# Four copies of each slot code for the one-hot compares, and a second expert product whose stationary operand is the activations

## The diff under test

The code of each token and expert is stored four times side by side, and the compare reads it in runs of four. The order of the overflow slots becomes (four quarters, two halves of 16). `expert_out` takes the hidden activations of the 128 chunk slots as the stationary operand and `w2` as the moving one, so that its result already lies slots by features; the copy to `yT` and the transposes are gone. The overflow slots go another way: GpSimd copies the hidden activations of an expert's 16 overflow slots into a zeroed tile `hid_over` of 32 columns per expert and FF chunk, and two batches of 16 small products (`overflow_out`, one after the fifth second product and its scatter, one after the eighth) write them to four groups of 32 partitions of one PSUM bank. The four output sums share two banks in place of four. The branch for more than 144 tokens in an expert is as it was, and isn't taken with these inputs.

```diff
...
     HR_BANK = [[3, 2] if e == 1 else [6, 1] for e in range(E)]
-    YT_BANK = 7
-    YS_BANK = [2] * (SC - 1) + [6]
-    SUM_BANK = [0, 4, 5, 3]
+    YS_BANK = [7, 2] * (E // 2) + [3]
+    SUM_BANK = [0, 0, 4, 4]
+    SUM_COL = [0, 1, 0, 1]
+    OVER = CAP - CHUNK
+    QUAD = 4
+    RUN = 4
...
-    def last_expert(k):
...
-        return min(k, E - 1)
...
         code0 = sb("code0", [128, S, E])
-        code = sb("code", [128, S, E], BF16)
+        code = sb("code", [128, S, E, RUN], BF16)
         most = sb("most", [128, 1], I32)
         slot_no = sb("slot_no", [128, CHUNK], BF16)
-        over_no = sb("over_no", [128, CAP - CHUNK, E], BF16)
+        over_no = sb("over_no", [128, E, OVER], BF16)
         take = sb("take", [128, S, SLOTS], BF16)
...
         xg = sb("xg", [128, E, CAP])
-        yT = sb("yT", [128, CAP, E])
+        hid_over = sb("hid_over", [128, E, FC, 2 * OVER])
         ys = sb("ys", [128, 3, D])
...
         score_done exp_done probT_ps probT_done wqkv_ps wqkv_done bqkv_ps bqkv_done turn_ps turn_done xnT_ps xnT_done
-        qkv_ps scd_done expd_done oT_ps oT_done xn_done xn3_hi xn3_rest xn3_mid yT_ps hr_ps hr_done scatter_done
+        qkv_ps scd_done expd_done oT_ps oT_done xn_done xn3_hi xn3_rest xn3_mid over_zeroed over_done hr_ps hr_done scatter_done
         ys_done ys_hi ys_rest ys_mid xg_ps xg_act y_ps h_ps h_done warm_done picked_zeroed owner_done stats_done
...
         x1_done qk_done sc0_done sc_done scm_done exps_done pn_done pv_done pv2_done gates_ps gates_read so_ps
-        x2_done xn3_lo slot_gate_done xg_done yT_done ys_ps ys_lo sum_ps""".split()
+        x2_done xn3_lo slot_gate_done xg_done ys_ps ys_lo sum_ps""".split()
         s = {n: sem(n) for n in names}
...
                    allow_small_or_imprecise_dtypes=True).then_inc(s["slot_done"], 1)
-            g.iota(over_no[:], pattern=[[1, CAP - CHUNK], [0, E]], base=CHUNK, channel_multiplier=0,
+            g.iota(over_no[:], pattern=[[0, E], [1, OVER]], base=CHUNK, channel_multiplier=0,
                    allow_small_or_imprecise_dtypes=True).then_inc(s["slot_done"], 1)
...
+            g.memset(hid_over[:], 0.0).then_inc(s["over_zeroed"], 1)
             g.memset(tor[:], 0.0).then_inc(s["tor_zeroed"], 1)
...
+            pool.wait_ge(s["most_done"], 1)
+            fullest = pool.alloc_register("fullest_for_pool")
+            pool.reg_load(fullest, most[0:1, 0:1])
+            with pool.If_lt(fullest, LIMIT + 1):
+                pool.wait_ge(s["over_zeroed"], 1)
+                for e in range(E):
+                    half_of = e // QUAD * OVER
+                    pool.wait_ge(s["hr_done"], 2 * (e + 1))
+                    g.tensor_copy(hid_over[:, e, :, half_of:half_of + OVER], hidr[:, e % 2, :, CHUNK:CAP]).then_inc(s["over_done"], 1)
+            with pool.Else():
+                pool.wait_ge(s["x2b_done"], 1)
...
                     if e >= 2:
-                        act.wait_ge(s["yT_ps"], e - 1)
+                        act.wait_ge(s["ys_ps"], e - 1)
+                        act.wait_ge(s["over_done"], e - 1)
                     act.wait_ge(s["hr_ps"], 2 * e + c + 1)
...
             dve.wait_ge(s["ident_done"], 1)
-            v.tensor_reduce(owner[:], ident[:].rearrange("p (n e) -> p e n", e=E), AX.X, ALU.add).then_inc(s["owner_done"], 1)
+            v.tensor_reduce(owner[:].rearrange("p (h j) -> p h j", j=QUAD),
+                            ident[:].rearrange("p (j h n) -> p h j n", j=QUAD, n=OVER), AX.X, ALU.add).then_inc(s["owner_done"], 1)
...
             dve.wait_ge(s["code_done"], 1)
-            v.tensor_scalar(code[:], code0[:], CODE, None, ALU.add).then_inc(s["code_done"], 1)
+            v.tensor_scalar(code[:], code0[:].rearrange("p t (e o) -> p t e o", o=1).to_broadcast([128, S, E, RUN]),
+                            CODE, None, ALU.add).then_inc(s["code_done"], 1)
...
                 dve.wait_ge(s["code_done"], 2)
-                v.tensor_tensor(take[:, t, 0:MAIN].rearrange("p (e n) -> p e n", e=E),
-                                slot_no[:].rearrange("p (o n) -> p o n", o=1).to_broadcast([128, E, CHUNK]),
-                                code[:, t].rearrange("p (e o) -> p e o", o=1).to_broadcast([128, E, CHUNK]),
+                v.tensor_tensor(take[:, t, 0:MAIN].rearrange("p (e n m) -> p e n m", e=E, m=RUN),
+                                slot_no[:].rearrange("p (o n m) -> p o n m", o=1, m=RUN).to_broadcast([128, E, CHUNK // RUN, RUN]),
+                                code[:, t].rearrange("p e (o m) -> p e o m", o=1).to_broadcast([128, E, CHUNK // RUN, RUN]),
                                 ALU.is_equal).then_inc(s["take_done"], 1)
-                v.tensor_tensor(take[:, t, MAIN:SLOTS].rearrange("p (n e) -> p n e", e=E), over_no[:],
-                                code[:, t:t + 1].to_broadcast([128, CAP - CHUNK, E]), ALU.is_equal).then_inc(s["take_done"], 1)
+                v.tensor_tensor(take[:, t, MAIN:SLOTS].rearrange("p (j h n) -> p h j n", j=QUAD, n=OVER),
+                                over_no[:].rearrange("p (h j) n -> p h j n", j=QUAD),
+                                code[:, t, :, 0:1].rearrange("p (h j) o -> p h j o", j=QUAD).to_broadcast([128, E // QUAD, QUAD, OVER]),
+                                ALU.is_equal).then_inc(s["take_done"], 1)
...
                 dve.wait_ge(s["xg_ps"], 1)
-                v.tensor_copy(xg[:, :, CHUNK:CAP], bank[GATHER_BANK[0]][:, 0:SLOTS - MAIN].rearrange("p (n e) -> p e n", e=E))\
+                v.tensor_copy(xg[:, :, CHUNK:CAP].rearrange("p (h j) n -> p h j n", j=QUAD),
+                              bank[GATHER_BANK[0]][:, 0:SLOTS - MAIN].rearrange("p (j h n) -> p h j n", j=QUAD, n=OVER))\
                     .then_inc(s["xg_done"], 1)
...
-                def by_feature(e):
-                    dve.wait_ge(s["yT_ps"], e + 1)
-                    v.tensor_copy(yT[:, :, e], bank[YT_BANK][:, 0:CAP]).then_inc(s["yT_done"], 1)
...
                 for e in range(E - 1):
-                    by_feature(e)
-                    if e < E - 2:
-                        for step in steps:
-                            step(e)
...
-                gated(SC - 3)
-                gated_rest(SC - 3)
-                by_feature(E - 1)
-                gated_low(SC - 3)
+                    for step in steps:
+                        step(e)
                 for step in steps:
...
                 for t in range(S):
-                    dve.wait_ge(s["sum_ps"], t + 1)
-                    v.tensor_tensor(res[:, t], bank[SUM_BANK[t]][:, 0:D], x2b[:, t], ALU.add).then_inc(s["res_done"], 1)
+                    dve.wait_ge(s["sum_ps"], t // 2 + 1)
+                    v.tensor_tensor(res[:, t], bank[SUM_BANK[t]][:, SUM_COL[t] * D:(SUM_COL[t] + 1) * D], x2b[:, t], ALU.add)\
+                        .then_inc(s["res_done"], 1)
             with dve.Else():
...
                     pe.wait_ge(s["hr_done"], 2 * (e + 1))
-                    if e:
-                        pe.wait_ge(s["yT_done"], e)
+                    if e >= 2:
+                        pe.wait_ge(s["ys_done"], e - 1)
                     for c in range(FC):
-                        last = mm(bank[YT_BANK][:, 0:CAP], w2_sb[:, e, c], hidr[:, e % 2, c], start=(c == 0), stop=(c == FC - 1))
-                    last.then_inc(s["yT_ps"], 1)
...
-                def by_slot(k):
-                    pe.wait_ge(s["yT_done"], last_expert(k) + 1)
-                    if k == 0:
-                        pe.wait_ge(s["hr_done"], 2 * 2)
-                    if 0 < k < SC - 1:
-                        pe.wait_ge(s["ys_done"], k)
-                    y = yT[:, 0:CHUNK, k] if k < E else yT[:, CHUNK:CAP].rearrange("p n e -> p (n e)")
-                    tr(bank[YS_BANK[k]][:, 0:D], y, ident[:]).then_inc(s["ys_ps"], 1)
+                        last = mm(bank[YS_BANK[e]][:, 0:D], hidr[:, e % 2, c, 0:CHUNK], w2_sb[:, e, c], start=(c == 0), stop=(c == FC - 1))
+                    last.then_inc(s["ys_ps"], 1)
...
+                def overflow_out(h):
+                    pe.wait_ge(s["over_done"], QUAD * (h + 1))
+                    for c in range(FC):
+                        for j in range(QUAD):
+                            e = h * QUAD + j
+                            last = mm(bank[YS_BANK[E]][2 * OVER * j:2 * OVER * (j + 1), 0:D], hid_over[:, e, c], w2_sb[:, e, c],
+                                      start=(h == 0 and c == 0), stop=(h == 1 and c == FC - 1))
+                    if h:
+                        last.then_inc(s["ys_ps"], 1)
...
                     for t in range(S):
-                        last = mm(bank[SUM_BANK[t]][:, 0:D], takeT[:, k, t * B:(t + 1) * B], ys3[:, k % 3, part],
-                                  start=(k == 0 and part == 0), stop=(k == SC - 1 and part == 2))
-                        if k == SC - 1 and part == 2:
+                        last = mm(bank[SUM_BANK[t]][:, SUM_COL[t] * D:(SUM_COL[t] + 1) * D], takeT[:, k, t * B:(t + 1) * B], ys3[:, k % 3, part],
```

(8 more changed lines are left out.)

## The computation

```python
def ffn(x, scores, expert_weights, expert_indices, w1, w2, bias):
    # x 4 x 128 x 128 (T = 512 tokens), E = 8 experts, FF = 512, top_k = 2
    xf = x.reshape(-1, hs)
    flat_idx = expert_indices.reshape(-1)
    flat_w = expert_weights.reshape(-1)
    order = argsort(flat_idx)
    tok = order // top_k
    xs = xf[tok]
    h = gelu(ragged_dot(xs, w1, tokens_per_expert))
    ys = ragged_dot(h, w2, tokens_per_expert) * flat_w[order][:, None]
    return zeros_like(xf).at[tok].add(ys).reshape(sl, bs, hs) + bias
```

## The kernel as it stood

| | before |
|---|---|
| median of 3 runs | 78.52 us (78.0 to 78.98) |
| the profiled execution's own time | 78.27 us |
| its span in the profile | 76.2 us |
| TensorE busy | 64.1 us (84%) |
| VectorE busy | 50.6 us (66%) |
| ScalarE busy | 33.6 us (44%) |
| GpSimd busy | 17.6 us (23%) |
| shares of the chain that ended last | TensorE 41%, VectorE 36%, DMA 6%, GpSimd 5%, issue 4%, ScalarE 3% |

### Its profile

One profiled execution on the slowest core, in us unless ns is written; L12 is line 12 of the kernel. 1 busy time (PEld: TensorE's weight loads), 2 busy tenths in 40 slices (PEclk: granted clock), 3 DMA queues, 4 the chain that ended last, 5 costly groups with the idle time before them and its releaser, 6 DMA issues.

```text
span 76.2 us, 1444 instructions
## 1 busy us (share of the span) xinstructions
PE 64.1 (84%) x482; PEld 46.0 (60%) x482; DVE 50.6 (66%) x184; ACT 33.6 (44%) x98; POOL 17.6 (23%) x52
## 2 busy tenths in 40 slices
PE   5978799999976699088889998969999999997900
PEld 1133486847531357057852456969999999996700
DVE  1235999999989999999998745045445445357640
ACT  3324339883336294461234485614614515513500
POOL 5405998522460006000045242000000000000000
PEclk9999999999999999857999999999999999999999
DMA  0999999994000000000000000000000000000013
GB/s 5 187 346 298 381 258 409 419 417 181 9 0 0 0 0 4 0 0 0 0 0 9 0 0 0 0 0 0 0 4 9 0 0 0 0 0 0 9 58 97
DMA packets 3627, 5.90 MB, mean 77 GB/s; under 512 B 673, under 2 KB 2338, under 8 KB 3618
## 3 DMA queue, kind: packets, MB, share of 16 engines
q1 hardware_dynamic: 3474, 5.52, 20.8%
q10 hardware_dynamic: 144, 0.26, 2.0%
HBM read 5.52 MB, written 0.26 MB: 76 GB/s over the span
## 4 chain that ended last, share of the span: by engine, by line
PE 41%; DVE 36%; DMA 6%; POOL 5%; issue 4%; ACT 3%; DVEq 0%; ACTq 0%; POOLq 0%
PE bank L986 11%; PE bank L997 9%; PE bank L1015 8%; PE bank L956 6%; DMA x_sb<-in_x 6%; DVE pv L643 3%; DVE take L513 3%; PE bank L1007 3%; PE bank L820 2%; DVE qk L563 2%; DVE sc L569 2%; DVE xn L554 2%; POOL rstd L312 2%; DVE stats L542 2%; POOL rstd L266 2%
## 5 line engine op out<-in xcount | busy, mean ns | idle before, releaser
L986 PE MATMUL bank<-xg,w_sb 128*128 128x144 f32 x64 | 9.4, 292 | 0.3 <-DVE xg L714 0.3
L997 PE MATMUL bank<-hid,w_sb 128*128 128x144 f32 x64 | 9.2, 286 | 0.0
L986 PEld LDWEIGHTS bank<-xg,w_sb 128*128 128x128 f32 x64 | 8.3, 191 | 0.7 <-issue 0.7
L997 PEld LDWEIGHTS bank<-hid,w_sb 128*128 128x128 f32 x64 | 8.4, 191 | 0.0
L420 ACT ACTIVATE ys<-ys 128x128 bf16<-128x128 f32 x9 | 2.7, 309 | 12.6 <-DVE ys L724 12.6
L1015 PE MATMUL bank<-ys,takeT 128*128 128x128 bf16 x108 | 7.6, 219 | 0.1
L1015 PEld LDWEIGHTS bank<-ys,takeT 128*128 128x128 bf16 x108 | 6.6, 98 | 0.6 <-ACT ys L420 0.2
L875 PE MATMUL bank<-ident_b,take 128*128 128x128 bf16 x36 | 3.9, 230 | 3.5 <-ACT takeT L372 2.1
L956 PE MATMUL bank<-take,xn 128*128 128x512 bf16 (+1 forms) x36 | 6.3, 327 | 0.4 <-ACT xn L400 0.2
L413 ACT ACTIVATE hid<-bank 128x288 f32<-128x288 f32 x16 | 6.4, 398 | 0.6 <-PE bank L986 0.4
L720 DVE COPY yT<-bank 128x144 f32<-128x144 f32 x8 | 3.4, 419 | 4.7 <-PE bank L997 4.7
(11 more groups left out here) (133 smaller groups left out, 127.9 us busy)
## 6 DMA issues: line engine op xcount, KB each, us to landing
w_sb<-in_w SPq DMA_DIRECT2D x8, 512.0 KB, 8.0
ws_sb<-in_w_self SPq DMA_DIRECT2D x1, 320.0 KB, 4.9
wc_sb<-in_w_cross ACTq DMA_DIRECT2D x1, 256.0 KB, 3.5
x_sb<-in_x SPq DMA_DIRECT2D x1, 256.0 KB, 4.2
ctx_sb<-in_ctxT SPq DMA_DIRECT2D x1, 256.0 KB, 4.6
out<-acc SPq DMA_DIRECT2D x2, 128.0 KB, 2.2
row_sb<-in_rows SPq DMA_DIRECT2D x1, 192.0 KB, 3.3
idx_sb<-in_exp_idx SPq DMA_DIRECT2D x1, 4.0 KB, 4.3
```

The source lines that it names most:

```text
L986: last = mm(bank[HR_BANK[e][c // 2]][:, c % 2 * CAP:(c % 2 + 1) * CAP], w1_sb[:, e, c * 128:(c + 1) * 128], xg[:, e], start=True, stop=True)
L997: last = mm(bank[YT_BANK][:, 0:CAP], w2_sb[:, e, c], hidr[:, e % 2, c], start=(c == 0), stop=(c == FC - 1))
```

## On the chip

Run time went down by 4.9%.

The changed kernel takes 74.50 us (median of 4 runs, 74.12 to 74.85) against 78.26 us of the kernel before: ratio 0.951, 95% interval 0.942 to 0.960. The profiled execution took 74.12 us, with a span of 72.3 us where before it was 76.2 us.

The account below looks back on a forecast made before the run. VectorE was taken to set the pace from 20.5 to 36.9 us, TensorE from 46.5 us on. Savings of 1.5 + 4.0 less 2.6 us added gave 2.9 us saved: 75.6 us, range 73.6 to 77.9.

Parts of the forecast that it names:

- Both named sources: VectorE's one-hot compares from 20.5 to 36.9 us, and TensorE's fixed round per expert from 46.5 us on.
- Compares: VectorE's one-hot compares: three go from 1.14 to 0.6 us, saving about 1.6 us, 1.5 after the wider code write.
- wider code write: VectorE's write of the repeated codes: gives back 0.1 us of the compares' saving.
- The third compare counted: VectorE compare running while GpSimd's last rstd takes 1.49 us; counted with the two on the chain of waits.
- Round and transposes: Expert stage on TensorE: 0.33 us per round, 2.3 over seven, plus about 1.7 us more; 4.0 us saved together.
- the ends of the stage: Wait for first yT copy (0.43 us and gaps), and at the end a copy and two transposes: about 1.7 us saved.
- Padded products: 32 small added products in two batches on TensorE: 2.6 us added, between 1.7 (parallel) and 7.0 (one after another).
- partial overlap: Guess that the padded products' four output quarters run partly in parallel, costing 2.6 us; no row shows which.
- GpSimd should keep up: GpSimd's eight copies in the expert stage should keep pace, since it is otherwise idle there.
- The strongest way to the other side: Padded products strictly one after another and compares at old pace: 3.0 us added, 81.5 us; slower had chance 0.08.

## Afterwards

### Why the prediction was right, and where its terms were off

The forecast was 75.6 us, in a range of 73.6 to 77.9, with 2.9 us saved; measured were 74.50 us and 3.76 us saved. Both named sources were there, at about the forecast size. In the profiles the added products cost 0.5 us less than allowed for and the compares gave 0.2 us more, which is most of what the saving has above the forecast. Luck has a part in the figure: the profiled execution escaped a loss that the forecast had not seen (GpSimd's clearing, below); it was the quickest of four, and the other three, 0.35 to 0.73 us longer, have no trace. Timed again beside other kernels, the same kernel saved 2.85 us (78.09 to 75.24).

**Main cause.** TensorE's fixed round per expert lost its transpose and a ninth of the columns of its second product (2.92 to 2.60 us), and VectorE's one-hot compares, two of which stand on the chain, went from 1.22 to 0.69 us. Each half alone gives its share: with only the expert stage changed, the stretch from the first expert product to the first output add is 24.13 us and not 26.00, as in the complete change (24.13); with only the codes changed, the stretch from the first statistics to the first expert product is 39.71 us and not 41.42 (complete change 39.69), and the kernel takes 76.46 us. Together 1.87 + 1.73 = 3.60 us. Of the 3.9 us between the two profiled spans another 0.43 us belong to the load of `x`, which happened to land earlier, and 0.13 us were lost after the last scatter.

**Compares: 1.5 us forecast, 1.73 measured.** The forecast took two elements at a time and 0.6 us per compare; the trace has 0.69 us, 0.60 on the chain. That a pair is enough is shown by a run with the codes stored only twice: 688 ns, the same. The Trainium skill, "VectorE: DVE Perf Modes", section "Mode 2×_1P", says that two packed bf16 values go through at a time when they are adjacent in memory; 1.22 to 0.69 us, and the equal 0.69 us with two copies, agree. The two compares on the chain gave 2 x 0.54 us, less 2 x 0.07 us for the overflow compares, which grew from 0.13 to 0.20 us each on the chain and which the forecast had not counted. The 0.1 us that it gave back for the wider code write was not seen: with the codes alone the write took 1.05 us where it took 1.01, and in both it ended about 0.1 us after an add of GpSimd that ran beside it.

**The third compare counted, as forecast.** The forecast counted a compare off the chain too, because GpSimd's last rstd of the norm (a reciprocal square root of one element) ran long beside it. It gave 0.53 us: the rstd went from 1.49 to 0.96 us, because in both kernels it ended 0.40 us after the compare. The first compare, 8 us earlier, the forecast left out; the last rstd started 15.56 us after the first statistics before and 15.30 after (15.32 with the codes alone changed), 0.26 us more.

**Round and transposes: 4.0 us forecast, about 4.1 measured.** The forecast took 0.33 us off each of seven rounds and 1.7 us off the ends of the stage. The expert stage became 1.87 us shorter although 2.06 us of padded products came in and the first product behind a batch took 1.18 instead of 1.04 us: 1.87 + 2.06 + 0.14 = 4.07 us. The second product takes 0.89 us, forecast 0.87.

**Padded products: 2.6 us forecast, 2.06 measured (1.01 and 1.05 a batch).** These are the small products of the overflow slots, 32 columns wide, that write four quarters of one output. The bounds of the forecast, from 1.7 us (four quarters in parallel) to 7.0 (one after another), held; the step that was off is the guess of "partial overlap". They overlap nearly fully: in the trace four instructions start within 20 ns of each other, and the next four 109 ns after them, so that a batch comes to 32 ns per instruction, against 111 ns in the second product. Order does it: with all products of one output quarter issued before the next quarter a batch takes 2.39 us, the expert stage 26.85 us, and the kernel 77.54 us, which is most of the gain gone (0.7 us of it lies ahead of the expert stage, from the clearing below). The Trainium skill, "TensorE: Matmul & The Clock Gate", section "Measured speedup vs the span model", gives a speedup of 2.38 times for three column tiles with 512 columns of moving data. Here four tiles with 128 columns take 32 ns per instruction where one that has only its own quarter beside it takes 109, which is 3.4 times.

**What the forecast missed: GpSimd's clearing of the padded tile.** It said that GpSimd should keep up in the expert stage, and its eight copies of the overflow activations do (0.24 us each, off the chain). But it put the clearing of the tile that they are copied into at nothing. That 0.96 us operation, early in the kernel, holds VectorE's write of the codes when it follows GpSimd's add: 1.83 us for a write that takes 0.23 us alone, and 0.66 us on the way to the last rstd. In the profile of the result the two missed each other, since the load that GpSimd's add needs came late; in the profiles of three other runs with the changed expert stage they met, and the last rstd started 15.95 to 16.00 us after the first statistics. With the clearing moved to where GpSimd idles the write was held by the add alone, the rstd started after 15.29 us, and the kernel took 73.89 us (0.947 of the kernel before, 0.943 to 0.950). How much of that time is the clearing's the times alone don't show, since the unmoved kernel beside it (75.24 us) lost its time in the profile elsewhere.

**The strongest way to the other side** was 81.5 us, from strictly serial products and compares at their old pace. The compares had the new pace in every run that had the repeated codes; even with one quarter after another the products cost 2.4 and not 3.5 us a batch, and the kernel took 77.54 us.

### What to carry to other kernels

Where a bf16 compare reads one operand with a repeated scalar, store the scalar twice side by side: 1024 elements went from 1.22 to 0.69 us here, and an operation of GpSimd that waited beside it ended as much sooner. When the output of a product is wanted transposed, swap stationary and moving operand rather than transpose afterwards, and issue leftover products that are 32 columns wide so that neighbours in the queue write different groups of 32 partitions (1.01 against 2.39 us for 32 instructions). Clear scratch tiles on GpSimd where VectorE is idle too.

### What the runs showed of the hardware that was not expected

- VectorE and GpSimd wait for each other in both directions. GpSimd's one-element rstd ended 0.40 us after VectorE's compare, whatever the compare's length (1.23 or 0.69 us). VectorE's code write took 0.23 us alone, 0.84 us when GpSimd's add was running, and 1.83 us when add and clearing followed each other, ending about 0.1 us after GpSimd. The Trainium skill, "SBUF — State Buffer", section "SBUF: two separate sides", describes a port pair that the two engines share and from which, with certain kinds of VectorE operations, whoever starts second is shut out; the trace agrees with these numbers, with one thing more: the clearing began while VectorE was already waiting, 0.8 us after the write's start, and still went first.
- 32 f32 instructions on four groups of 32 output partitions take 32 ns each in alternating order, because four of different groups start within 20 ns of each other. Group by group they take 75 ns each in the mean: 109 ns where an instruction has only its own group beside it, like the 111 ns of a full product, and two per 109 ns where one group passes into the next.
- A kernel's time moved by a microsecond with how long TensorE's lower clock lasted: from the exponentials to the gather it took 10.87 us with 1.2 GHz from 33 to 39 us, 9.77 us with 1.2 GHz from 31 to 34 us, and 9.76 us where the clock stayed at 2.4 GHz. In all three TensorE had been idle for 1.88 or 1.89 us just before, so the idle time doesn't tell which it will be.
- In one profile the four products ahead of the attention scores took 3.75 us instead of 1.98, with the granted clock shown as full; the trace doesn't say why. That run's stretch from the first statistics to the first expert product was 41.50 us instead of 39.69.
